# First MoE: four waits of GpSimd, between its row writes, for signals of TensorE

## What was changed

Three new waits on `gu`, the count of finished halves of the shared expert's first matmuls (two to a task): 13 is the first half of task 6, 15 that of task 7, 17 that of task 8. The last takes the place of the wait for the fifth `down`. A fourth new wait is for the second `turn_x`. The writes themselves, their order among each other and every other engine's program stay.

```diff
-    yield from [..., ("heed", "turnable", 4)] + first[6:11] + [("heed", "cnt", 2)] + first[11:]
+    yield from [..., ("heed", "turnable", 4)] + first[6:11] + [("heed", "cnt", 2)]
+    yield from first[11:15] + [("heed", "gu", 13)] + first[15:] + [("heed", "gu", 15)]
...
-    yield from spread(0, 2, 0) + [("heed", "down", 5)] + spread(0, 3, 0) + [("tag", 0, 2)] + spread(0, 2, 1) + [("index", 0, 0), ("index", 0, 1)]
+    yield from spread(0, 2, 0) + [("heed", "gu", 17)] + spread(0, 3, 0) + [("heed", "tx", 2), ("tag", 0, 2)] + spread(0, 2, 1) + [("index", 0, 0), ("index", 0, 1)]
```

More of the change, by code:

```diff
@@ L132, in order @@
     yield from [("deposit", 0, 0), ("logits", 0, 2, 3)] + high(parts[2]) + low(*parts[:2])
-    yield from [("unturn", 0, 3, 6), ("unturn", 0, 2, 6), ("untwist", 0, 1, 6), ("heed", "turnable", 4)] + first[6:11] + [("heed", "cnt", 2)] + first[11:]
+    yield from [("unturn", 0, 3, 6), ("unturn", 0, 2, 6), ("untwist", 0, 1, 6), ("heed", "turnable", 4)] + first[6:11] + [("heed", "cnt", 2)]
+    yield from first[11:15] + [("heed", "gu", 13)] + first[15:] + [("heed", "gu", 15)]
     yield from high(parts[3]) + part_of("gu", 4) + [("pick", 0, 1)] + part_of("down", 3) + [("sel", 0, 1), ("shift", 0, 1)]
     yield from part_of("tm", 4) + [("raise", 0, 1), ("count", 0, 1, 6)] + low(*parts[2:4]) + [("place", 0, 1, 6), ("choose", 0, 1)] + marks(0, 2, 3)
-    yield from spread(0, 2, 0) + [("heed", "down", 5)] + spread(0, 3, 0) + [("tag", 0, 2)] + spread(0, 2, 1) + [("index", 0, 0), ("index", 0, 1)]
+    yield from spread(0, 2, 0) + [("heed", "gu", 17)] + spread(0, 3, 0) + [("heed", "tx", 2), ("tag", 0, 2)] + spread(0, 2, 1) + [("index", 0, 0), ("index", 0, 1)]
     yield from [("tag", 0, 3)] + spread(0, 3, 1) + high(*parts[4:6]) + part_of("gu", 5) + part_of("tm", 5)
```

## The program it belongs to

```python
x = x + 0.5 * ffn(layernorm(x))      # first MoE: the change acts here
x = x + attention(layernorm(x))
x = x + 0.5 * ffn(layernorm(x))      # second MoE
# ffn, for 2048 tokens of width 256, 8 experts, 2 of them for each token:
scores = softmax(x @ gate_w); topk_w, topk_idx = top_k(scores, 2)
g = silu(einsum('td,edh->teh', x, w_gate)) * einsum('td,edh->teh', x, w_up)
routed = einsum('teh,ehd,te->td', g, w_down, comb)
shared = silu(x @ sw_gate) * (x @ sw_up) @ sw_down
out = routed + shared
```

## Where the time went without the edit

| | before |
|---|---|
| median of three runs | 886.54 us (886.06 to 890.75) |
| the profiled execution | 889.05 us, span 887.3 us |
| TensorE (PE) busy | 863.4 us, 97% |
| VectorE (DVE) busy | 673.5 us, 76% |
| ScalarE (ACT) busy | 552.9 us, 62% |
| GpSimd (POOL) busy | 391.1 us, 44% |
| chain that ended last: row writes, POOL L1922 | 1% of the span |
| chain that ended last: all of PE | 46% of the span |

### One profiled run, no edit

The page is one execution under the profiler, slowest core; times in us unless marked ns, Lnnn a source line. Parts: engine busy times, 40 slices in busy tenths (PEclk is TensorE's granted clock), DMA queues, the critical chain, the costliest instruction groups (busy, mean ns, idle before and its releaser), DMA issues.

```text
span 887.3 us, 18848 instructions
## 1 busy us (share of the span) xinstructions
PE 863.4 (97%) x5705; PEld 775.7 (87%) x5705; DVE 673.5 (76%) x2365; ACT 552.9 (62%) x1615; POOL 391.1 (44%) x527
## 2 busy tenths in 40 slices
PE   8999998999999999999999999999999999999997
PEld 4788898788887999988999998999999998789996
DVE  7887668688898987776687766878587676757786
ACT  6765454567565777776666776667567674435562
POOL 0577886200001442433243344555258684236671
PEclk9999999999999999999999999999999999999999
DMA  9254996640001110001000001999001043634484
GB/s 347 103 166 152 328 336 241 145 82 1 25 1 48 37 37 24 25 1 37 13 1 2 1 1 57 292 302 247 1 24 50 25 154 144 250 98 134 125 273 151
DMA packets 54515, 99.40 MB, mean 112 GB/s; under 512 B 5968, under 2 KB 38864, under 8 KB 52368
## 3 DMA queue, kind: packets, MB, share of 16 engines
q1 hardware_dynamic: 46736, 76.35, 27.2%
q0 software_dynamic: 7680, 21.83, 7.8%
HBM read 46.57 MB, written 51.60 MB: 111 GB/s over the span
## 4 chain that ended last, share of the span: by engine, by line
PE 46%; POOL 3%; DVE 3%; issue 1%; DMA 1%; ACT 1%; DVEq 0%; SPq 0%; POOLq 0%
PE ps L858 22%; PE ps L863 19%; PE ps L1110 3%; POOL SP L1968 2%; PE ps L1025 1%; PE ps L996 1%; POOL xg L1922 1%; DMA RAW<-yr 1%; PE ps L901 0%; DVE RR L1390 0%; DMA yr<-FA,IDX 0%; DVE PA L1390 0%; DVE X L1689 0%; DVE xl L1390 0%; ACT SP L1359 0%
## 5 line engine op out<-in xcount | busy, mean ns | idle before, releaser
L1968 POOL TENSOR_SCALAR SP<-SP,RC 128x128 f32<-128x128 f32 (+1 forms) x256 | 192.4, 768 | 243.8 <-DVE RC L1849 243.6
L1390 DVE TENSOR_TENSOR RR<-ps,RR 128x256 fp32r<-128x256 f32 (+2 forms) x322 | 157.5, 524 | 70.2 <-ACT RR L1154 69.8
L863 PE MATMUL ps<-RR,RA 128*128 (+1 forms) x894 | 163.9, 321 | 5.5 <-issue 2.5
L1359 ACT ACTIVATE SP<-SP,NB 128x128 f32<-128x128 f32 (+1 forms) x256 | 113.5, 445 | 68.6 <-DVE NB L1839 68.3
L1154 ACT ACTIVATE RR<-ps 128x256 fp32r<-128x256 f32 (+2 forms) x322 | 137.3, 469 | 26.9 <-PE ps L858 24.1
L863 PEld LDWEIGHTS ps<-RR,RA 128*128 128x128 f32 x894 | 131.0, 190 | 11.0 <-issue 9.2
L858 PE MATMUL ps<-xh,RR 128*128 128x512 f32 x368 | 132.7, 404 | 0.0
L1936 POOL DMA_INDIRECT yr<-FA,IDX x78 | 84.8, 1088 | 48.0 <-DVE FA L1725 17.3
L1799 DVE SCALAR_TENSOR_TENSOR PA<-R,IW,PA 128x128 f32<-128x128 f32 x240 | 84.6, 414 | 28.1 <-ACT R L1351 28.0
L863 PE MATMUL ps<-RR 128*128 128x256 f32 x768 | 103.8, 285 | 0.0
L863 PEld LDWEIGHTS ps<-RR 128*128 128x128 f32 x768 | 97.1, 191 | 1.2 <-DVE RR L1390 0.7
(11 more groups left out here) (248 smaller groups left out, 1791.9 us busy)
## 6 DMA issues: line engine op xcount, KB each, us to landing
xg<-stage SPq DMA_DIRECT2D x15, 1161.0 KB, 15.8
FA<-xg SPq DMA_DIRECT2D x78, 129.0 KB, 2.4
kept<-RR SPq DMA_DIRECT2D x8, 1216.0 KB, 6.4
RR<-kept SPq DMA_DIRECT2D x8, 1216.0 KB, 10.9
X<-yr POOLq DMA_DIRECT2D x6, 512.0 KB, 6.0
RAW<-yr SPq DMA_DIRECT2D x6, 512.0 KB, 5.9
RAW<-wex_in SPq DMA_DIRECT2D x8, 352.0 KB, 8.0
RAW<-wsh_in SPq DMA_DIRECT2D x6, 384.0 KB, 8.6
```

The costliest lines, as they stand in the source:

```text
L863: return e.matmul(o, a, c, start=start, stop=stop, skip_group_check=True)
L1359: ins = e.activation(SP[:, k, i, o:o + w], SP[:, k, i, o:o + w], ACT.Exp, scale=-1.0, bias=NB[:, k, 2 * i + z:2 * i + z + 1], accum_out=SM ...
L1390: return e.tensor_tensor(o, p, q, alu)
L1968: ins = e.tensor_scalar(SP[:, k, i, o:o + w], SP[:, k, i, o:o + w], RC[:, k, 2 * i + z:2 * i + z + 1], None, ALU.mult)
```

## On the chip

New time over old: 1.0033, so close to no change.

The change made the kernel slower: 890.91 us (median of 34 runs, 888.41 to 894.16) against 888.21 us for the kernel before in as many runs beside it. The ratio is 1.0033, 95% interval 1.0024 to 1.0041: about 2.9 us (the medians lie 2.7 us apart). The profiled execution took 892.21 us, 1.3 us above the median; it has a span of 890.4 us, and TensorE is still busy for 97% of it (865.2 us); the shares of the chain are the same as before, 46% TensorE and 1% row writes. The page doesn't show where the time went; the stretch from 49 to 140 us shows most of it.

The account below looks back on a forecast made before the run. The prediction took the kernel to be bound by TensorE (97% busy). Of a last row write likely 1.2 us later it put 0.8 us on the whole time: 886.54 + 0.8 = 887.3 us, range 885.2 to 889.6.

Parts of the forecast that it names:

- nothing to win beside the writes: TensorE's three tasks where the change acts: they run without waiting, so there is no idle time to win.
- Which of the four waits count: GpSimd's new waits: the first two delay writes 1.1 and 1.8 us, the third costs almost nothing, the fourth is met before.
- The delay of the last write: GpSimd's last row write, at 75.52 us before: moves by 0 to 1.8 us, likely 1.2.
- What the later row writes cost: ScalarE's drain of tile 4 waits as much longer, later tiles' four buffers take back a part: 0.8 us on the whole.
- the way to a much slower kernel: Shifted row writes meet three more slow ones, adding 5 us to the 1.2, never regained: 892.5 us; slower 0.07.

## Afterwards

### Why the prediction was wrong

It forecast 0.8 us more, from 886.5 to 887.3, no change by half a per cent. The kernel took 0.33% more (0.24 to 0.41), 890.91 us beside 888.21 us, which is about 2.9 us: still under half a per cent, but outside the range that was given, 885.2 to 889.6. Of the distance to the forecast value a part is the kernel before, which over 34 runs lay 1.7 us above the median of three that the forecast started from; 2.9 us on top of that median would have been 889.4, just inside. That the time fell outside is so in part chance. The change itself was sized at less than a third.

**The main cause.** GpSimd's last row write came 2.6 us later (78.12 for 75.52 us), and with it came two things that TensorE needs about 5 us later: the rows for tile 9 of the expert stage, whose fetch waits for all 32 row writes, and the first write back of a result, which stands behind the row writes in GpSimd's own order and frees the buffer for tile 4. TensorE waited 3.36 us there (2.43 for the fetch, 0.93 for an operand) where it had waited 0.59, and then ran at half its clock until about 90 us. With only the fetch of tile 9 put off by about 2 us, the row writes not delayed, the kernel lost 0.33% (0.20 to 0.45); with only the write backs put off by 1.1 us it lost 0.24% (0.12 to 0.35). Each path is enough by itself.

**That there was nothing to win beside the writes was right.** TensorE's three tasks of the shared expert started at the same times to 0.01 us with and without the waits.

**Which of the four waits count was right.** The forecast had two of them delay the writes and the other two be met on arrival. The first two alone cost 0.31% (0.20 to 0.43); the last two alone made no difference that was measured (ratio 0.999, 0.9976 to 1.0004).

**The delay of the last write was the first step that failed.** The forecast had the third group of writes start 1.8 us late, and it started 2.0 us late (54.27 for 52.25): that part was right. But it then took time off, for a move of 0 to 1.8 us, likely 1.2, because a slow write of 2.64 us, seen at 57.93 in the kernel before, might be quicker at another time. The delay grew instead, to 2.6 us. Here the slowness went with a time and not with a write. VectorE ran four subtractions with both inputs in SBUF, one of 704 columns and three of 512, from 57.06 to 59.74 us, in the same place with and without the change, and the write that met them ended at about 60.57 us, whichever write it was: begun at 57.93 it took 2.64 us, at 57.47 in the changed kernel 3.10, and with the last two waits alone, begun at 59.08, it took 1.39. By that time the kernel before had five of the writes of the third and fourth groups behind it, the changed one only three: two writes of 1.26 us (0.96 and 0.30 between), 2.5 us of the 2.6. Two further writes beside VectorE's subtractions from 53.84 us took 1.29 and 1.30 us instead of 0.96. The forecast counted the four writes of the third group at their undisturbed pace, ending near 59.1 (its own rows give 58.8; 59.1 is where a fifth could start); the last of them ended at 61.8.

The trace shows that the slow writes and the subtractions coincide, not by what one holds up the other; no run here moved the subtractions. Nor is each such write slow: with the last two waits alone, one begun at 62.03 us, 0.01 us ahead of three more of these subtractions, took 0.96. The Trainium skill, on its page "SBUF — State Buffer", section "Who interferes with whom", says that a VectorE instruction with two SBUF inputs contends with a GpSimd instruction that reads SBUF. By that rule a write that reads its rows' places from SBUF waits beside such subtractions; the writes of 3.10 us beside them and 0.96 us elsewhere agree, the one at 62.03 shows no such wait. The same section also tells of a probe in which `tensor_tensor`, the operation of these subtractions, did not stall a DMA, so what holds the writes stays open.

**What the later row writes cost was the second step.** The forecast let four buffers take back a part, 0.8 us of 1.2. It followed the path of the write backs only, though the fetch of tile 9 was known to wait for all row writes; that fetch was never put into the sum. In the kernel before there was no slack on that path: the weight load for the turn of tile 9 already waited 0.3 us for the fetch. So the delay reached TensorE at once. Some of it did come back: in the traces TensorE was 5.1 us late at the hidden step of tile 10 (90.99 for 85.87 us), 4.0 us late some 45 us on, about 1.4 us from 160 to 600 us, after the kernel before had waited and slowed down near 136 us, which the changed one did less, and 3.1 us late at the end. The whole program lost 2.9.

**The clock was not in the sum at all.** Behind the wait TensorE was granted 0.50 to 0.59 of its clock, 1.2 of 2.4 GHz, until about 90 us, and one hidden step took 2.12 us instead of 1.23. Filling the wait with matmuls that nothing reads kept the clock at 1.00 and brought the mean granted clock of the run from 0.9932, as it was with the first two waits alone, back to 0.9963 (the kernel before: 0.9961), but gained only 0.8 us on those runs (0.0 to 1.7), and 0.22% of loss (0.12 to 0.32) stayed. The filling itself held up a step by as much as 0.7 us, an estimate from the trace, so this gain may be too small for the clock's part. The Trainium skill's page "TensorE: Matmul & The Clock Gate", section "HAM oscillation — how this bites in real kernels", describes a wait for a DMA after which the next matmuls run at half the clock; the trace of the changed kernel agrees, with 0.50 from 85 to 87.5 us. The trace with the write backs alone put off had a wait of 2.31 us and 1.00 behind it, so a wait of this length doesn't always bring it.

Also in the forecast, the way to a much slower kernel adds up to 892.7 us (886.54 + 1.2 + 5), not 892.5. It named more slow writes as the danger, and that is the direction in which the delay went wrong: three were slowed where the kernel before had two in the same stretch.

What stays open: how the loss divides between the wait and the clock behind it, and what in the subtractions holds the writes.

### What to carry to other kernels

When an engine's queue of writes is delayed, list all who wait for its last element, those behind it on the same engine and those who wait for the data, and take the delay on whichever has the least slack in the trace; one tight consumer was enough here. Count what the delay brings after it too: a clock that falls behind a wait, and later waits that give some of it back. A slow instruction in a trace may be slow because of what another engine does at that moment: look whether it ends with that, before counting on its getting faster or keeping its length elsewhere. A wait put where it only let such a stretch pass cost nothing that these runs show.

### What the runs showed of the hardware

An indirect write of GpSimd of 128 rows takes 0.96 us undisturbed and up to 3.10 us beside VectorE's run of subtractions on two SBUF inputs; three writes begun at 57.47, 57.93 and 59.08 us, in three kernels, ended at 60.57, 60.57 and 60.47. A write begun at 62.03, 0.01 us ahead of such a run, took 0.96. A wait of TensorE of 2.4 us, once with 0.9 and once with 0.3 us more behind the next step, brought the granted clock down to 0.50 to 0.57 for the stretch from 85 to 87.5 us; a wait of 2.31 us in another kernel's trace didn't. In the 36 runs of the changed kernel the mean granted clock went from 0.991 to 0.997, and 0.001 less of it went with 0.73 us more.
